# Separate columns for the masked corners of tall blocks, joined once per group

## What was changed

Corners of tall blocks start from the constant, as the others do, and write to a buffer of their own, `row_corner`, of 2 x 8 columns. Ahead of the last unit of a group VectorE waits until the last tall corner is read, and one tensor_tensor of 128x16 takes the maximum of `row_corner` and the tall columns of `row_max`, in place. TensorE's transpose waits for it by a new semaphore.

```diff
--- before.py
+++ after.py
@@ -93,6 +93,7 @@
 
 MAX_UNITS = max_units()
 NUNIT = len(MAX_UNITS)
+LAST_TALL = max(s for s, (_, parts) in enumerate(MAX_UNITS) if any(i >= TALL for i, *_ in parts))
 EARLY = 18
 LEAD_AT = {5: range(0, 2), 6: range(2, 7), 7: range(7, 14), 8: range(14, 26)}
 LEAD, LEAD_EARLY = 26, 12
@@ -206,9 +207,10 @@
     def __init__(self, nc, ctx):
         self.ps = ctx.enter_context(nc.psum_tensor("ps_max", [P, 3, 512], F32))
         self.row_max = [ctx.enter_context(nc.sbuf_tensor(f"row_max{i}", [P, 2 * NBLOCK], F32)) for i in range(2)]
+        self.row_corner = [ctx.enter_context(nc.sbuf_tensor(f"row_corner{i}", [P, 2, TALL], F32)) for i in range(2)]
         self.masked = [ctx.enter_context(nc.sbuf_tensor(f"masked{i}", [P, HALF], BF16)) for i in range(2)]
         self.qk_in = [ctx.enter_context(nc.semaphore(f"qk_in{i}")) for i in range(3)]
-        self.unit_done, self.buffer_read = (ctx.enter_context(nc.semaphore(n)) for n in ("unit_done", "buffer_read"))
+        self.unit_done, self.buffer_read, self.joined = (ctx.enter_context(nc.semaphore(n)) for n in ("unit_done", "buffer_read", "joined"))
 
 
 QK_IN = 16 * 4 * GH
@@ -257,13 +259,21 @@
         best = mx.row_max[m % 2][:, NBLOCK * pair + i:NBLOCK * pair + i + 1]
         src = mx.ps[:, bank, at:at + n]
         if masking:
-            start = best if i >= TALL else 2.0 * MASKED
+            if i >= TALL:
+                best = mx.row_corner[m % 2][:, pair, i - TALL:i - TALL + 1]
             ins = nc.vector.tensor_tensor_reduce(mx.masked[use % 2][:, at:at + n], src, keep["mask_bf"][:, HALF - n:HALF],
-                                                 1.0, start, ALU.add, ALU.max, best)
+                                                 1.0, 2.0 * MASKED, ALU.add, ALU.max, best)
         else:
             ins = nc.vector.reduce_max(best, src, AX)
         at += n
     ins.then_inc(mx.buffer_read, 1)
+
+
+def join_units(nc, dve, mx, m):
+
+    tall = mx.row_max[m % 2][:].rearrange("p (a i) -> p a i", a=2)[:, :, TALL:NBLOCK]
+    dve.wait_ge(mx.buffer_read, reads_until("max", m, LAST_TALL))
+    nc.vector.tensor_tensor(tall, tall, mx.row_corner[m % 2][:], ALU.max).then_inc(mx.joined, 1)
 
 
 class Routing:
@@ -1098,6 +1108,8 @@
         @block.vector
         def _(dve):
             def reduce_unit(m, s):
+                if s == NUNIT - 1:
+                    join_units(nc, dve, mx, m)
                 take_unit(nc, dve, mx, keep, m, s)
 
             def negate(m):
@@ -1208,6 +1220,7 @@
 
             def turn_max(m):
                 bank_free("turn", m)
+                pe.wait_ge(mx.joined, m + 1)
                 pe.wait_ge(buffer_read, reads_until("max", m, NUNIT - 1))
                 nc.tensor.transpose(ps_max[0:2 * NBLOCK, bank_of("turn", m), 0:P], row_max[m % 2][:], keep["ident"][:]).then_inc(turned, 1)
```

## What the kernel has to compute

```python
scores = jnp.einsum('bhqd,bhkd->bhqk', q, k) / jnp.sqrt(jnp.float32(HEAD_DIM))
scores = jnp.where(mask, scores, jnp.float32(NEG))      # mask: lower triangle
attn = jax.nn.softmax(scores, axis=-1)
out = jnp.einsum('bhqk,bhkd->bhqd', attn, v)
```

## The kernel as it stood

| | us |
|---|---|
| median of three runs | 727.99 |
| lowest and highest | 724.39, 730.52 |
| profiled execution, span | 719.9 |
| PE busy | 641.8 (89%) |
| DVE busy | 561.2 (78%) |
| ACT busy | 448.1 (62%) |

### Profiler output for the unedited kernel

One profiled execution on the slowest core, in us unless ns is written; L12 is line 12 of the kernel. 1 busy time (PEld: TensorE's weight loads), 2 busy tenths in 40 slices (PEclk: granted clock), 3 DMA queues, 4 the chain that ended last, 5 costly groups with the idle time before them and its releaser, 6 DMA issues.

```text
span 719.9 us, 14732 instructions
## 1 busy us (share of the span) xinstructions
PE 641.8 (89%) x4352; PEld 390.9 (54%) x4352; DVE 561.2 (78%) x1865; ACT 448.1 (62%) x998; POOL 318.4 (44%) x444
## 2 busy tenths in 40 slices
PE   3868899999999999999999999999766989999960
PEld 2745544444444545444545444444266978887850
DVE  3667889999999997999897989884555866565645
ACT  4751167888778677777677767778713536565630
POOL 4951522323222362233784133665653716665650
PEclk9985589999999999999999989999977999999985
DMA  5685112122114102213322121311282123332319
GB/s 139 186 253 150 24 30 59 23 56 54 23 43 110 45 22 54 51 43 82 82 58 66 42 50 47 97 32 51 62 259 71 60 49 91 87 92 81 93 57 335
DMA packets 82943, 59.55 MB, mean 83 GB/s; under 512 B 40256, under 2 KB 69696, under 8 KB 82864
## 3 DMA queue, kind: packets, MB, share of 16 engines
q1 hardware_dynamic: 77072, 47.17, 24.5%
q0 software_dynamic: 4320, 8.92, 3.7%
q10 hardware_dynamic: 1472, 2.51, 1.0%
HBM read 32.45 MB, written 23.48 MB: 78 GB/s over the span
## 4 chain that ended last, share of the span: by engine, by line
PE 59%; DVE 15%; issue 5%; DMA 4%; SPq 3%; POOL 2%; ACT 2%; ACTq 0%; POOLq 0%; DVEq 0%
PE ps_out L1242 13%; PE ps_scores L1189 13%; PE ps_max L243 11%; DVE masked L261 6%; PE ps_ffn L1684 4%; DVE row_max L264 3%; PE ps_ffn L1667 2%; PE ps_ffn L1669 2%; PE ps_ffn L1668 2%; PE ps_ffn L1676 2%; PE ps_ffn L1647 2%; DMA spare<-y_tok 1%; POOL x_sorted L356 1%; PE ps_ffn L1655 1%; PE ps_ffn L1635 1%
## 5 line engine op out<-in xcount | busy, mean ns | idle before, releaser
L1060 ACT ACTIVATE probs<-ps_scores 128x512 f32<-128x512 f32 (+2 forms) x640 | 306.6, 563 | 111.3 <-PE ps_scores L1189 110.4
L243 PE MATMUL ps_max<-k_rows,q_diag 64*128 64x512 f32 (+7 forms) x768 | 232.4, 404 | 16.8 <-DMA q_diag<-q_parts 6.1
L1189 PE MATMUL ps_scores<-q_diag,k_rows 64*128 64x512 f32 (+2 forms) x640 | 210.3, 424 | 0.2 <-ACT probs L1060 0.2
L264 DVE TENSOR_REDUCE row_max<-ps_max 128x1 f32<-128x512 f32 x256 | 164.7, 684 | 10.1 <-PE ps_max L243 9.6
L1189 PEld LDWEIGHTS ps_scores<-q_diag,k_rows 64*128 64x128 f32 x640 | 104.0, 191 | 115.6 <-ACT probs L1060 103.1
L1242 PE MATMUL ps_out<-probs,v_one 128*32 128x512 f32 (+3 forms) x1536 | 160.6, 505 | 1.1 <-POOL probs L957 1.1
L243 PEld LDWEIGHTS ps_max<-k_rows,q_diag 64*128 64x128 f32 x768 | 121.0, 197 | 74.4 <-DVE row_max L261 41.7
L957 POOL TENSOR_SCALAR_AFFINE_SELECT probs<-probs 128x512 f32<-128x512 f32 x128 | 81.8, 640 | 165.9 <-ACT probs L1060 165.6
L261 DVE CUSTOM_DVE_ANT_0 masked<-ps_max,mask_bf,row_max 128x512 bf16<-128x512 f32 (+7 forms) x256 | 131.2, 513 | 9.0 <-PE ps_max L243 9.0
L261 DVE CUSTOM_DVE_ANT_0 masked<-ps_max,mask_bf 128x64 bf16<-128x64 f32 (+7 forms) x256 | 114.2, 451 | 10.4 <-PE ps_max L243 10.3
L1419 POOL DMA_INDIRECT y_tok<-y,rows x71 | 68.0, 957 | 55.9 <-DVE y L1502 55.3
(11 more groups left out here) (205 smaller groups left out, 845.0 us busy)
## 6 DMA issues: line engine op xcount, KB each, us to landing
rows<-x_sorted SPq DMA_DIRECT2D x71, 65.0 KB, 1.9
q_diag<-q_parts SPq DMA_DIRECT2D x64, 72.0 KB
k_rows<-k_parts SPq DMA_DIRECT2D x60, 64.0 KB
heads_out<-heads SPq DMA_DIRECT2D x128, 18.0 KB
x_all<-in_L_attn_x SPq DMA_DIRECT2D x4, 512.0 KB
q_parts<-qh SPq DMA_DIRECT2D x8, 256.0 KB, 3.1
k_parts<-kh SPq DMA_DIRECT2D x8, 256.0 KB, 3.2
q_parts<-ql SPq DMA_DIRECT2D x8, 256.0 KB, 3.5
```

Source lines behind the costliest of these rows:

```text
L243: ins = nc.tensor.matmul(mx.ps[:, bank, at:at + n], keep["q_diag"][slot][rows, i, :, :].rearrange("p h r -> p (h r)"), keep["k_rows"][slot ...
L264: ins = nc.vector.reduce_max(best, src, AX)
L1060: nc.scalar.activation(probs[:, c % SLOTS_P, h:h + together, 0:w], ps_scores[:, i % 4, 0:together * w].rearrange("p (h w) -> p h w", h=tog ...
L1189: nc.tensor.matmul(out, k_rows[slot][rows, P * j:P * j + P], moving, start=True, stop=True).then_inc(scores_done, 1)
```

## A guess before measuring

Neither TensorE nor VectorE, both nearly full, was taken as the limit alone. Corners free 15.5 us of VectorE, joins cost at most 4, net 12; a little under half reaches the end: 727.99 - 6 = 722 us, range 714 to 729.

## Timing with the edit

The kernel now needs 1.3% less time.

The first six runs of the kernel after the change took 716.15 us (713.07 to 720.86), beside 726.19 us (721.82 to 734.50) for six of the kernel before: ratio 0.9872, 95% interval 0.9841 to 0.9903. A later comparison of the same two kernels, twelve runs against seventeen, gave 718.25 and 726.87 us, ratio 0.9923 (0.9884 to 0.9963). The times given are medians of all runs, while a ratio is formed only from the fast ones (up to 1.5% above the fastest run of the same kernel), so it is not the quotient of the two times beside it. The change makes the kernel about 1% faster.

A forecast was written before the change was run, and what follows sets the result against it.

The forecast's parts named there:

- The corners give back 60 ns each, 15.5 us of VectorE.: Attention stage, VectorE: without a start value from memory, each of 256 corner reductions frees about 60 ns issue time, 15.5 us.
- The joins cost at most 4 us, net 12.: VectorE: 16 joins at 0.23 us each add at most 4 us with waits, leaving VectorE 12 us less to do.
- A little under half reaches the end, 5 to 6 us.: Whole kernel: of VectorE's net 12 us, 5 to 6 us shorten the run, 727.99 to 722.
- taking up the rest: Attention stage: TensorE's own work and its waits for ScalarE's exponentials absorb the saving that does not reach the end.
- The chain of waits alone: Chain runs through corner line L261 for 6% of the span, 43 of 288 us busy; that share passes 2 us.
- VectorE's full time: If VectorE set the pace throughout, its whole net saving of 12 us would reach the end.
- within 1%: Whole kernel: time after the change within 1% of before, chance 0.58.
- faster by more: Whole kernel: faster by over 1% after the change, chance 0.37.
- The way to a slower kernel,: Before each group's last unit, join drains VectorE, delaying transpose: 0.5 us a group, 8 us, 736 us; slower by over 1% 0.05.

## Review

### Why the prediction was right

The prediction was 722 us, 6 under the 728 of the kernel before, in a range of 714 to 729. The kernel took 716.15 us in its first six runs (ratio 0.9872, 0.9841 to 0.9903) and 718.25 us in twelve later ones (0.9923, 0.9884 to 0.9963).

The main cause of the gain: half of the 512 corner reductions had read their start value from a memory column, and that operand made each hold VectorE some 60 ns longer, 15.6 us in all; the change gives them a constant. With separate columns and join in place, but the constant read from a memory column, the corners were back at 513 ns and the kernel at 726.77 us, ratio 0.9999 (0.9963 to 1.0036): the whole gain gone.

Point by point:

- *The corners give back 60 ns each, 15.5 us of VectorE.* Right: means of 513 and 451 ns became one of 452. That the cost lies in the operand and not in its being fresh, the prediction had not asked; the run with the constant from memory settled it.
- *The joins cost at most 4 us, net 12.* Too high a price: by the starts in the trace a join holds VectorE 0.08 us, about 1.5 us in all, so the net is about 14; the profiles' busy times differ by 12.3. Without the joins the kernel took 716.42 us; at one clock (0.924) that is an estimated 1 us less than with them, within the noise of four runs.
- *A little under half reaches the end, 5 to 6 us.* This step was a judgment between 2 and 12 us, and its size held; that it came so close is in part luck, as nothing in the prediction gives the half. At one mean granted clock the kernels stand 5.9 us apart; where both traces show full clock, four groups take 1.35 us less, an estimated 5 us over 16. The waits of TensorE's maxima loads for VectorE fell by 4.8 us (48.6 to 43.8), while its largest wait, for ScalarE's exponentials, rose from 90.0 to 91.8: that wait is what the prediction had named as taking up the rest. The chain of waits alone (2 us) would have said too little and VectorE's full time (12) too much: neither engine sets the pace alone.
- *The first result of about 9 to 10 us* was larger than that, for the most part through chance of clock: those six runs had a mean granted clock of 0.929, the twelve later ones 0.923, and over the runs 0.01 of clock goes with 4 us. The prediction had no term for it, and the likelihood of "within 1%" (0.58) over "faster by more" (0.37) reads well or badly by which set one takes: 1.3% or 0.8%.
- *The way to a slower kernel,* a join that drains VectorE before each transpose, did not happen: the wait before the join was over when it came, and the reduction behind it began 0.08 or 0.09 us later in 15 groups of 16, 0.28 us in the other.

What stayed unseen is that the price of VectorE's time is not one number. With 15 us more on it (all 512 corners reading a start value) the kernel lost about 16 us, ratio 1.0215 (1.0132 to 1.0299), and the chain's VectorE share rose from 15% to 28%. At one mean clock an estimated 12 of these 16 us are left, and where the traces show full clock an estimated 9; with 14 us less the same two measures give a gain of 6 and 5. So the price was 0.6 to 0.8 on the way up and about 0.4 on the way down. The first rests on four runs and one trace, and the reason for the difference was not isolated. That the lower clock in the slowed kernel (0.912 against 0.921) is a consequence of TensorE waiting more is likely, but it was not isolated.

### What to carry to other kernels

Price an instruction by the distance between starts in the timeline, not by the length of its record, and compare two forms of one instruction at the same width: here a per-partition start value read from memory cost 60 ns whatever the width, as much as 60 columns. Where two engines share the pace, expect only a part of what is taken from one to reach the end, and do not expect the same part of what is added: here, at one clock, about 0.4 and 0.6 to 0.8. Before a difference of 1% is believed, set the mean granted clocks of the two kernels beside it: here 0.01 of clock went with 4 us, two thirds of the change.

### What the runs showed of the hardware

- A fused reduction takes about 1.04 ns a column (285 ns at 128 columns, 686 at 512, by the trace of the kernel before from 130 to 230 us), and reading its start value from memory adds about 60 ns at every width from 64 to 512 (280 against 222 ns, 746 against 686), whether the column was written just before or long before. The Trainium skill, "Vector Engine (DVE) Microarchitecture Reference", 5.2 Measured stream behaviour on trn2, has 1.0417 ns per column plus about 75 ns an instruction for built-in operations of one or two sources. The trace agrees: 256 columns take 0.35 us from start to start, 267 ns and about 80.
- A VectorE tensor_tensor of 128x1 with both sources in SBUF stood 8.78 us while GpSimd worked through four tensor_tensors of 128x1024. Added 256 times, such instructions made the kernel about 34 us slower, a lower clock included, where the engine's own time for them is 18. The join of this change is of the same kind (two SBUF sources); its 16 records range from 165 to 358 ns, so it met GpSimd for a fraction of a microsecond at most. That is in part luck of place: in the trace of the kernel after, the first join starts at 79.85 us and GpSimd's four tensor_tensors, 9.28 us of them, at 82.66. Moved next to that work it could cost what the 8.78 us show.
- A memset of 128x1, which reads nothing, added 2.4 us of busy time in 256 uses, and its record lies inside that of the next reduction.
